# Weights of the third feed-forward prepared one chunk earlier, and rounded products in the first feed-forward

### What does this kernel compute?

```python
# first feed-forward: integer weights, hidden size 384
SCALE = 1.0 / 127.0
wg, wu, wd = (w.astype(f32) * SCALE for w in (w_gate, w_up, w_down))
h = silu(x @ wg.T) * (x @ wu.T)
x_out = h @ wd.T

# third feed-forward: 8 experts, top 2, hidden size 256
scores = xt @ gate_w
ew, ei = top_k(scores, 2); ew = softmax(ew)
wE = sum(ew * (ei == expert))
h = gelu(xt @ w1[e] + b1[e], approximate=False)
o = h @ w2[e] + b2[e]
y = layernorm(xt + o, ln_g[e], ln_b[e])
out = sum over e of wE[e] * y
```

### What does the change do?

In the third feed-forward the three preparations of the next expert move from the step of chunk 1 to that of chunk 0: ScalarE rounds ahead of the squares, GpSimd splits and centres ahead of the scales of that step, VectorE sums after the step's sums and addition. In the first feed-forward the normalised x is split into two rounded parts, the gate and up weights stay whole numbers, converted by ScalarE to float32r, and each product becomes two rounded ones. The factor 1/127 of the gate moves into Silu's scale, and that of up and down into the down weights. VectorE's scaling is gone. The next part reserves the place of the rounded area in its memory.

```diff
--- before.py
+++ after.py
@@ -726,15 +726,20 @@
 
 
 def l0_ffn(nc, m, A, sem, sb, norm):
     F = 384
     FT = F // P
     SCALE = 1.0 / 127.0
+    m.rounded.fresh()
+    x_high, x_low = norm.split_xnT()
+    w_up = m.rounded.take("l0f_w_up", [P, 2, F], F32R)
     wi = sb("l0f_wi", [P, 3, F], I32)
-    w = sb("l0f_w", [P, 3, F])
+    w_down = sb("l0f_w_down", [P, F])
     sg = sb("l0f_sg", [P, 2, CH])
     hT = sb("l0f_hT", [P, 2, FT, CH])
     w_in, w_all = norm.loads(1)
-    w_scaled = sem("l0f_w_scaled")
+    w_set = sem("l0f_w_set")
     up_done = sem("l0f_up_done")
     sg_done, h_done = sem("l0f_sg_done"), sem("l0f_h_done")
     down_done, x_done = sem("l0f_down_done"), m.x_done
@@ -742,20 +747,23 @@
     def sync(sp):
         sp.dma_start(wi[:, :, :], A["L0_ffn_w"]).then_inc(w_in, 16)
 
-    def dequantise(dve):
-        dve.wait_ge(w_in, w_all)
-        nc.vector.tensor_scalar(w[:, :, :], wi[:, :, :], SCALE, None, ALU.mult).then_inc(w_scaled, 1)
+    def widen(act):
+        act.wait_ge(w_in, w_all)
+        nc.scalar.activation(w_up[:, :, :], wi[:, 0:2, :], ACT.Copy).then_inc(w_set, 1)
+        nc.scalar.activation(w_down[:, :], wi[:, 2, :], ACT.Copy, scale=SCALE * SCALE).then_inc(w_set, 1)
 
     def tensor(pe):
         def gates(c):
             norm.wait_xnT(pe, c)
+            cs = slice(c * CH, (c + 1) * CH)
             for f in range(FT):
                 s = c * FT + f
                 if s >= 2:
                     pe.wait_ge(h_done, s - 1)
                 for half in range(2):
-                    nc.tensor.matmul(m.ps[:, 2 * (s % 2) + half, :], w[:, half, f * P:(f + 1) * P], m.xnT[:, c * CH:(c + 1) * CH],
-                                     start=True, stop=True).then_inc(up_done, 1)
+                    out, lhsT = m.ps[:, 2 * (s % 2) + half, :], w_up[:, half, f * P:(f + 1) * P]
+                    nc.tensor.matmul(out, lhsT, x_high[:, cs], start=True, stop=False)
+                    nc.tensor.matmul(out, lhsT, x_low[:, cs], start=False, stop=True).then_inc(up_done, 1)
 
         def down(c):
             if c >= 2:
@@ -764,10 +772,10 @@
                 pe.wait_ge(h_done, c * FT + f + 1)
                 for j in range(TPC):
                     mm = nc.tensor.matmul(m.ps[:, 4 + c % 2, j * P:(j + 1) * P], hT[:, c % 2, f, j * P:(j + 1) * P],
-                                          w[:, 2, f * P:(f + 1) * P], start=(f == 0 and j == 0), stop=(f == FT - 1), skip_group_check=True)
+                                          w_down[:, f * P:(f + 1) * P], start=(f == 0 and j == 0), stop=(f == FT - 1), skip_group_check=True)
             mm.then_inc(down_done, 1)
 
-        pe.wait_ge(w_scaled, 1)
+        pe.wait_ge(w_set, 2)
         for c in range(NC):
             gates(c)
             if c:
@@ -778,7 +786,7 @@
         for s in range(NC * FT):
             norm.copy_xnT(act, s // FT + 1)
             act.wait_ge(up_done, 2 * s + 1)
-            nc.scalar.activation(sg[:, s % 2, :], m.ps[:, 2 * (s % 2), :], ACT.Silu).then_inc(sg_done, 1)
+            nc.scalar.activation(sg[:, s % 2, :], m.ps[:, 2 * (s % 2), :], ACT.Silu, scale=SCALE).then_inc(sg_done, 1)
 
     def vector(dve, after):
         def add(c):
@@ -798,14 +806,14 @@
         add(NC - 1)
 
     return Part([(x_done, norm.done(c)) for c in range(NC)], tensor=tensor, vector=vector, scalar=scalar, sync=sync,
-                before_norm={"vector": dequantise})
-
+                before_norm={"scalar": widen})
 
 
 def l1_attn(nc, m, A, sem, sb, norm):
     H, HD = 16, 8
     HB = NT // 2
     SCALE = HD ** -0.5
+    sb("rounded", [P, 2 * T + 2 * 384])
     wqk = sb("l1a_wqk", [P, 2, D])
     rope = sb("l1a_rope", [P, P])
     w = sb("l1a_w", [P, 5, D])
@@ -1468,12 +1476,12 @@
                 act.wait_ge(step, 2 + RANK_STEPS)
                 nc.scalar.activation(gap[:, :], gap[:, :], ACT.Exp).then_inc(exps, 1)
             if n == 4:
-                for c in range(NC):
-                    turn(c)
+                for k in range(NC):
+                    turn(k)
+            if c == 0 and e + 1 < E:
+                round_weights(e + 1)
             if n:
                 squares(n - 1)
-            if c == 1 and e + 1 < E:
-                round_weights(e + 1)
         squares(STEPS - 1)
 
     def gpsimd(pool):
@@ -1492,6 +1500,8 @@
         split_weights(0)
         for n in range(STEPS):
             e, c = divmod(n, NC)
+            if c == 0 and e + 1 < E:
+                split_weights(e + 1)
             if n >= 4:
                 pool.wait_ge(y_set, n - 3)
             pool.wait_ge(squared, n + 1)
@@ -1502,8 +1512,6 @@
             if n == 0:
                 pool.wait_ge(wte_set, 1)
             nc.gpsimd.tensor_tensor(wrs[:, n % 4, :], rs[:, n % 4, :], wte[:, c * TPC:(c + 1) * TPC, e], ALU.mult).then_inc(scales, 1)
-            if c == 1 and e + 1 < E:
-                split_weights(e + 1)
 
     def vector(dve, after):
         count = [0]
```

### What did one profiled run look like?

How to read it: one execution, slowest core, us unless ns; L and a number is a source line. 1 busy time by engine, 2 the same in 40 slices (tenths; PEclk the granted TensorE clock), 3 DMA queues, 4 the chain that set the end, 5 groups by cost and what they waited for, 6 DMA issues and landing times. The chain is left out here.

```text
span 1127.3 us, 17905 instructions
## 1 busy us (share of the span) xinstructions
PE 908.3 (81%) x6590; PEld 612.6 (54%) x6590; DVE 646.1 (57%) x1445; ACT 429.1 (38%) x1018; POOL 510.8 (45%) x458
## 2 busy tenths in 40 slices
PE   4558999999998878267899789995998996398983
PEld 2113333333433446154566678885895766388883
DVE  6757676767670155979687556778103666542324
ACT  2324664665556421014111365674344211032221
POOL 4335978897888611052322344554200001156561
PEclk9658999999998988758799599998899998599997
DMA  4800110011000000001000000121100000266664
GB/s 156 238 1 2 29 31 13 18 30 30 3 1 23 1 22 8 0 15 39 1 2 2 10 10 19 46 95 33 43 1 1 1 10 28 77 199 207 201 205 137
DMA packets 38747, 55.95 MB, mean 50 GB/s; under 512 B 6682, under 2 KB 26146, under 8 KB 38534
## 3 DMA queue, kind: packets, MB, share of 16 engines
q1 hardware_dynamic: 36166, 49.70, 14.9%
q0 software_dynamic: 2496, 5.12, 1.4%
HBM read 43.66 MB, written 10.94 MB: 48 GB/s over the span
## 5 line engine op out<-in xcount | busy, mean ns | idle before, releaser
L671 DVE TENSOR_REDUCE arena<-ps 128x2 f32<-128x1024 f32 (+2 forms) x192 | 177.6, 956 | 87.6 <-PE ps L487 55.4
L420 POOL TENSOR_TENSOR arena<-arena 128x1024 f32<-128x1024 f32 (+3 forms) x105 | 201.2, 1957 | 37.9 <-ACT arena L606 37.8
L606 ACT ACTIVATE arena<-ps 128x512 f32<-128x512 f32 (+3 forms) x320 | 138.6, 489 | 89.4 <-PE ps L519 56.2
L117 POOL TENSOR_SCALAR vareps<-meanvar 128x4 f32<-128x4 f32 x32 | 8.0, 251 | 236.2 <-DVE meanvar L98 236.2
L511 PE MATMUL ps<-arena 51*128 51x512 bf16 (+3 forms) x384 | 91.0, 342 | 18.1 <-ACT arena L606 6.8
L511 PEld LDWEIGHTS ps<-arena 51*128 51x128 bf16 x384 | 27.0, 94 | 105.0 <-ACT arena L606 58.6
L2076 PE MATMUL ps<-arena 128*128 128x128 f32 x624 | 78.2, 280 | 0.0
L152 PE MATMUL ps<-ident,xn 128*128 128x128 f32 x128 | 26.4, 356 | 62.1 <-DVE x L922 19.9
L2076 PEld LDWEIGHTS ps<-arena 128*128 128x128 f32 x624 | 74.7, 196 | 0.0
L420 POOL TENSOR_TENSOR xnT<-xnT,arena 128x1024 f32<-128x1024 f32 (+1 forms) x28 | 52.7, 1902 | 40.5 <-ACT xnT L606 40.5
L487 PE MATMUL ps<-arena 48*128 48x512 bf16 (+3 forms) x320 | 56.8, 351 | 16.8 <-DVE arena L671 14.1
(11 more groups left out here) (340 smaller groups left out, 2034.4 us busy)
## 6 DMA issues: line engine op xcount, KB each, us to landing
arena<-in_L_ffn_w SPq DMA_DIRECT2D x39, 512.0 KB
arena<-scratch SPq DMA_DIRECT2D x32, 192.0 KB, 4.0
arena<-in_L_ffn_w SPq DMA_DIRECT2D x16, 256.0 KB, 3.3
scratch<-arena SPq DMA_DIRECT2D x12, 256.0 KB, 4.0
arena<-expert_rows SPq DMA_DIRECT2D x8, 256.0 KB, 4.7
scratch<-arena SPq DMA_DIRECT2D x4, 384.0 KB, 5.7
scratch<-arena SPq DMA_DIRECT2D x12, 128.0 KB, 4.2
x<-in_x SPq DMA_DIRECT2D x4, 256.0 KB, 3.9
```

The costliest lines, as they stand in the source:

```text
L420: nc.gpsimd.tensor_tensor(e, e, weight[:, at:at + k].unsqueeze(1).broadcast_to([P, 2, k]), ALU.mult).then_inc(weighed, 1)
L606: nc.scalar.activation(probs(g)[:, 2 * p + e, 0:wd], m.ps[:, BANK[h, e], 0:wd], ACT.Exp, scale=SCALE).then_inc(exps, 1)
L671: nc.vector.tensor_reduce(out, scores, AX.X, ALU.max, negate=True).then_inc(max_set, 1)
```

### How fast was the old version?

| | us |
|---|---|
| median of 3 runs | 1120.84 |
| lowest, highest | 1120.64, 1128.33 |
| profiled execution, device time | 1129.11 |
| its span in the trace | 1127.3 |

### What happened to the run time?

Change in run time: -1.5%.

| | before | after |
|---|---|---|
| median, us | 1122.37 (4 runs, 1120.64 to 1128.33) | 1110.17 (4 runs, 1105.07 to 1112.24) |
| profiled execution, span, us | 1127.3 | 1108.4 |

The ratio is 0.9849, 95% interval 0.981 to 0.9888: faster by 1.5%. The forecast was 1104.8 of 1120.84, a ratio of 0.9857. The two medians of the table, of four runs each, are only 12.2 us apart, a ratio of 0.989; against 1124.86, the median of 31 later runs of the kernel before, the kernel after is 14.7 us lower, 0.987. So the gain is clear, and its size is known to a few us.

A forecast was written before the change was run, and what follows sets the result against it. Both changed stages were taken to end when TensorE's in-order work ends. From 1120.8 us, 9.5 came off for the third feed-forward and 6.5 for the first, giving 1104.8 us, range 1099 to 1111.

The forecast's parts named there:

- GpSimd's subtraction comes too late; take 9.5 us off: Third feed-forward: new experts' first products wait for GpSimd's subtraction, queued behind second-chunk scales; moving it earlier saves 9.5 us.
- seven boundaries: Third feed-forward: seven places where a new expert begins, six with recorded waits, 8.5 us together, 1.33 us in one shown.
- the tails: Third feed-forward: modelled tails of the products, counted with the seventh boundary in the 9.5 us; no size of their own.
- The first chunk's scales come 2 us late and nobody wants them: Third feed-forward: first chunk's scales come some 2 us later behind the centring, used two steps on; nothing given back.
- Rounded products save 10 us, a microsecond per chunk is given back, the start cancels; 6.5 us: First feed-forward: 2.6 us less per chunk, 10 at most; 1 us per chunk returned; start's 3 us mostly cancelled; worth 6.5.
- The other side: a starved TensorE keeps its clock low, 1132 us: First feed-forward starves TensorE: rounded passes cost 0.43 us, down products 11 us more, late scales eat other gain; slower 0.03.

The follow-up runs named there:

- the first four experiments: Against the kernel before: third feed-forward alone changed, 0.9911; first feed-forward alone, 0.9943; only GpSimd's queue reordered, 0.9913; first feed-forward with whole-number weights, unrounded products, 0.9968.

### Why was the prediction right, and where its parts were not?

**The main cause.** Of the roughly 16.9 us that the ratio of 0.985 stands for, about 10 come from the third feed-forward and about 6.4 from the first. In the third, the first rounded product of each new expert stood waiting for the low part of that expert's weights, because GpSimd made it behind the layer-norm scales of the second chunk: six waits, 8.5 us together, and none is left. With the third feed-forward changed alone the kernel was 0.9911 of before (0.9879 to 0.9942) and the stage 9.7 us shorter; with nothing but GpSimd's two jobs put ahead of the scales, in the same step as before, 0.9913 (0.9878 to 0.9948) and the stage 10.1 us shorter. That settles it as an order in one queue. The first feed-forward changed alone gave 0.9943 (0.9915 to 0.9972). The larger part of it comes from transposes that no longer wait for VectorE to scale the weights (3.6 us by the ratio without rounded products), the smaller from the rounded products.

**"GpSimd's subtraction comes too late; take 9.5 us off."** The mechanism is right, and the 9.5 us came out through two errors that offset each other. I counted seven boundaries, which makes 1.36 us for each; only six had a wait, and they cost more: five long gaps of 4.97 us became 3.40 and the step behind each lost another 0.03, 1.60 us in all, and at the first boundary the gain was 2.13. That is 10.1 us in six, 1.69 for each. My own terms did not add up to 9.5 either: 8.5 us of recorded waits and a seventh of 1.33 make 9.8 without the tails. The boundary into the third expert had no wait in any of the four traces with GpSimd's old order. In the step ahead of it TensorE also does the small products of the norm's biases, so that step is long (10.15 us in the trace before) and GpSimd is done in time; the low part is ready at 674.9 us, over 7 us ahead of the product:

```profile
674.13 0.73 POOL L1484 TENSOR_TENSOR rounded<-arena,rounded 128x256 fp32r<-128x256 f32 x1
...
682.10 0.48 PE L1384 MATMUL ps<-rounded 128*128 128x512 f32 x1
```

Of the 10.1 us the profile after gave 1.3 back. There a stretch with the lowered clock around that same place was longer:

```profile
672.00:676.00 4.00, 2.62 (x16) 2.47 (x15) 2.70 (x5) 0.29 (x3) 2.24 (x4) 0.77 0.00 0
676.00:680.00 4.00, 4.00 (x12) 3.10 (x12) 1.28 (x3) 1.04 (x2) 1.20 (x2) 0.50 0.00 0
680.00:684.00 4.00, 4.00 (x26) 3.69 (x25) 1.55 (x5) 1.16 (x7) 0.00 (x0) 0.87 0.26 66
```

```profile
666.00:670.00 4.00, 4.00 (x18) 3.68 (x17) 1.42 (x3) 0.00 (x0) 0.55 (x2) 0.50 0.00 0
670.00:674.00 4.00, 4.00 (x15) 3.42 (x14) 0.01 (x1) 1.37 (x2) 0.00 (x0) 0.50 0.00 0
674.00:678.00 4.00, 4.00 (x25) 3.70 (x24) 2.17 (x6) 1.48 (x9) 0.04 (x1) 0.85 0.00 0
```

These are stretches of 4 us, first of before and then of after: busy us of PE, PEld, DVE, ACT and POOL, then the granted clock, the DMA share and GB/s. A clock of 0.50 is 1.2 GHz, 1.00 is 2.4 GHz. Both dips begin during the small products of the norm's biases (670.1 to 676.3 us before, 662.1 to 668.9 after), in the middle of which TensorE waited 1.4 us for VectorE. The two steps there took 15.6 us before and 16.9 after, and 15.5 to 16.9 in the traces of three kernels with the old order, so I put the difference down to chance.

**"The first chunk's scales come 2 us late and nobody wants them."** Right in what it says of the wait: with the scales behind the centring they come 2.7 us later within their step, and no step took longer.

**"Rounded products save 10 us, a microsecond per chunk is given back, the start cancels; 6.5 us."** The sum held: 6.1 us in the two traces, 6.4 by the ratio. Its terms did not. From the first product of a chunk to that of the next (of the last, to the last downs) the traces of before and after differ by 2.0, 1.3, 1.3 and 0.7 us, and the start gives 0.7. In chunks 1 to 3 the give-back was therefore 1.3, 1.3 and 1.9 us of 2.6, more than the 1 us I took, by the waits of 0.78, 0.79 and 1.87 us for VectorE's product and the Silu ahead of it, and because the rounded products start 0.23 us apart here, not 0.22. The first chunk ran at the lower clock throughout after the change (5.26 us) and for about the first 4 us before it (7.34 us). With the old products it took 6.35 and 7.14 us in two other traces, and with unrounded products and the earlier start 5.83; with rounded products it took 4.22 us where the first feed-forward was changed alone. So that chunk's saving hangs on the clock as much as on the rounding.

**The credit was misplaced.** I wrote the start down as nothing and gave the rounding 6.5 us. With whole-number weights but unrounded products, that is with the transposes freed from VectorE's scaling and no split, the kernel was already 3.6 us faster (ratio 0.9968, 0.9937 to 0.9998). In its trace the last downs ended 4.5 us sooner than before the change, against 6.1 with the rounding, measured from the last projection products ahead of the stage. So the rounded products add between 1.6 us (these traces) and 2.8 us (ratios). The intervals overlap, and the old code alone differs by 1.0 us between three traces, so the runs do not fix the share closer. The split takes back what the freed start gives: the first product starts 5.80 us behind those projection products without it, 8.05 with it, and 8.76 in the kernel before.

**Why the absolute time lies high in the range.** The forecast ratio, 0.9857, was met to a tenth of a per cent by the ratio of 0.9849, but the median of 1110.2 is 5 us above 1104.8, near the upper end of the 1099 to 1111 that I gave. The kernel before had 1120.84 as the median of three runs; 31 later runs of it had 1124.86, from 1118.67 to 1130.93. I started from a low draw. From there the kernel after is 14.7 us lower, not the 16.0 forecast. In the trace after, the unchanged last attention also took 2.0 us more. Windows of its start, before and then after, show half of it: the clock comes back 3 us after the products begin at 793.77, and over 5 us after they begin at 779.06:

```profile
794.00:796.00 2.00, 2.00 (x5) 1.56 (x6) 0.00 (x0) 0.05 (x1) 2.00 (x2) 0.50 0.00 0
796.00:798.00 2.00, 2.00 (x8) 1.60 (x7) 0.00 (x0) 1.03 (x1) 1.38 (x2) 0.74 0.00 0
798.00:800.00 2.00, 2.00 (x19) 1.96 (x18) 0.00 (x0) 1.02 (x1) 0.00 (x0) 1.00 0.00 0
```

```profile
780.00:782.00 2.00, 2.00 (x6) 1.56 (x5) 0.00 (x0) 0.00 (x1) 2.00 (x3) 0.50 0.00 0
782.00:784.00 2.00, 2.00 (x6) 1.52 (x6) 0.00 (x0) 1.02 (x1) 0.67 (x1) 0.50 0.00 0
784.00:786.00 2.00, 2.00 (x17) 1.91 (x16) 0.00 (x0) 1.02 (x1) 0.00 (x0) 0.90 0.00 0
```

From the first weight product of that attention to its first tall one the traces of before, after and the first four experiments took 24.3, 25.2, 25.1, 24.7, 25.2 and 25.2 us. Before was the luckiest draw of that stretch, so I don't put this down to the change.

**"The other side: a starved TensorE keeps its clock low, 1132 us."** The loss did not come about, but its mechanism did, once and briefly. The first chunk ran at the lower clock also after the change. Behind it the clock of the kernel after was at 1.00 from 409 us until the last downs were done, through the waits of up to 1.87 us. With the first feed-forward changed alone the same code had the same waits, and there the clock fell in the last downs: the 48 took 7.15 us instead of 5.52, 1.6 us more. Where all rounded chunks stood together with an unrounded first one it did not fall. Why it fell in one of three traces stays open.

### What carries over to other kernels?

When an engine waits at regular boundaries for a job that another engine has had time for, look first at the order in that engine's queue: moving one job ahead of work that nobody needs soon brought about 10 us here. Price a cheaper product together with what prepares its operand: here the passes cost half, but the split ahead of the first one and the evacuation behind each slice left 1.6 to 2.8 us of a possible 10. And time both kernels side by side and often, since one median of three runs was 4 us below that of 31.

### What I had not expected of the hardware

VectorE's normalising of four tiles takes 1.12 us, and 3.02 to 3.03 us in the three traces in which GpSimd makes its first two subtractions of the first feed-forward (2.50 us) at that time; with unrounded products and no subtractions it was 1.12. In the trace after, two of the four instructions took 1.28 and 1.31 us, each ending within 0.1 us of the end of one subtraction, and the two behind them 0.33 each. The Trainium skill, SBUF — State Buffer, "Who interferes with whom", says that a `tensor_scalar` on VectorE in its two-port mode and a GpSimd operation exclude one another for a whole instruction. The trace agrees in size: 1.9 us longer, with the subtractions hardly slowed (1.27 us each against 1.26 for one without VectorE beside it); which mode VectorE was in it does not name.

An unrounded product of 512 columns is two recorded passes of 0.43 us at the full clock. The Trainium skill, FP8 and Floating Point Precision, "TensorE Precision Notes", gives four passes for true float32; the trace agrees if each recorded one holds two, since a rounded product of the same size starts 0.22 us after the one before.
